# ScalarE takes the attention results out of their bank, and the side work of the second attention moves to other slots

## The chip, the cores and the metric

The kernel runs on one core of one Trainium2 chip. The metric is the device time of one execution in microseconds. Three runs of the kernel before took 744.89, 746.36 and 746.95 us, a median of 746.36.

## The reference

The input x has 2 batches of 1024 tokens with 128 features. Four blocks follow each other, each as x + layernorm(block(layernorm(x))), without learned scales:

```
a = softmax(causal(q k^T) / sqrt(8)) v   per head, 16 heads of 8;  a Wo + bo
f = (silu(x Wg^T) * (x Wu^T)) Wd^T       hidden 384, weights are integers / 127
a = softmax(q k^T * 128^-0.5) v          16 heads of 8, weights times (sigmoid(mask) > 0.5)
m = sum over 4 of 16 experts (2 of 4 groups) weighted by a sigmoid router, and 2 shared experts
```

All of it is in fp32; the hidden size of an expert is 128.

## The kernel before

There are four attentions, numbered 0 to 3: the causal one for batch 0 and batch 1, then the one without a mask for batch 0 and batch 1. Heads are worked on in 8 pairs. A pair of a causal attention has 9 chunks of scores, a pair of the other has 16; a chunk is 512 columns for both heads of the pair, so attentions 0 and 1 have 72 chunks and attentions 2 and 3 have 128. Attention 1 follows 0 without a break, and 3 follows 2; between 1 and 2 there is a break, since attention 2 needs the FFN of batch 0, its norms and new projections.

For each chunk k TensorE writes the scores into one of two pairs of banks (SB = 2), ScalarE takes the exp into one of six buffers of probabilities (RING = 6), GpSimd zeroes the upper triangle on the diagonal blocks of the causal ones, and TensorE multiplies the probabilities with the values into the bank O_BANK, bank 4. In its own order TensorE issues at step k the scores of chunk k + 2 and then the values of an older chunk: k - 2 in a causal attention; in the others, at every even k, those of the two chunks before. All results of a pair gather in O_BANK. VectorE's `evacuate` (L854) waits until the pair's values are done (`pv_done`), copies the bank into `o_all` (L860, 128x512 fp32), raises `o_taken`, and then spreads the values of the pair three further on (`load_v`, three buffers `v_cur`). The first values of the next pair wait for `o_taken`, and TensorE works in order.

Every engine has a hand-written order. Beside the chunks stand generators of side work: each yields the step at which its next piece may come. On TensorE and ScalarE the step is the chunk number k, and the piece comes after the chunk's own work; on VectorE `pair_at` turns k into a pair p of the attention, and all pieces of pair p come **before** its `evacuate`. Pieces whose step lies beyond the last chunk come after the attention. The tables L124 to L127 hold the steps: PROJECT (the output projection of the attention before, two halves), TURN (transposes for the FFN or the experts), ITEMS_AT (the six gate/up/down items of the FFN) and PREP (transposes, projections and the parts of q and k for the attention after).

In attention 1 the side work is that of batch 0: `project`, the residual with its norm (`residual_and_norm`, L751), the FFN, the next residual with its norm, and the preparation of attention 2. A norm needs 1/sqrt(var): either by a power on GpSimd (`ask_for_power` and `power_known`), or by 13 small steps on VectorE, a seed and three Newton steps (`inverse_deviation`, L715). `residual_and_norm` yields `pair_at` of k + 5, k + 9 and k + 14 between its pieces. In attention 1 all norms take Newton steps but the last, that of attention 2's input, which takes the power, and only after all eight pairs:

```
yield pair_at(i, k + 9)
moments(x[:, b * TB:(b + 1) * TB, :])
if by_power[1] and i == 1:
    yield PAIRS
inverse_deviation(by_power[1])
```

PREP[2] = 84 lies beyond the 72 chunks of attention 1, so transposes and projections for attention 2 all come after it. When the results of an attention are stored (SyncE: numerators to `ctxT`, GpSimd: denominators to `denT`), the next may overwrite `o_all`; the first copy of an attention waits for `ctx_stored` and `den_stored`. After attention 3 ScalarE loads the table for Silu (L665) and the experts' stage begins, with TensorE two gate and up products ahead.

Of the kernel before, what the change touches and what calls it, by code (L numbers as in the profile page):

```python
# [8 lines left out]
ACT = mybir.ActivationFunctionType  # L9
# [13 lines left out]
PAIRS = H // 2  # L23
# [24 lines left out]
CAUSAL = (True, False)  # L48
# [60 lines left out]
LAYER = [i // B for i in range(INSTANCES)]  # L109
BATCH = [i % B for i in range(INSTANCES)]  # L110
CHUNKS_OF = [PAIRS * len(score_chunks(CAUSAL[l])) for l in LAYER]
BASE = [sum(CHUNKS_OF[:i]) for i in range(INSTANCES + 1)]
# [6 lines left out]
NB = 3  # L119
GROUPS = ((0, 2), (2, 5), (5, 8))  # L120
AUG_STEP = 8
V_STEP = 4

PROJECT = {1: (14, 18), 2: (6, 10), 3: (13, 17)}  # L124
TURN = {1: (38, 40), 2: (32, 34), 3: (38, 40)}
ITEMS_AT = {1: 43, 2: 38}
PREP = {1: 25, 2: 84, 3: 84}  # L127
BOUND_AT, FLAG_AT = 16, 21
ROUTER_AT = 44
COMB_AT = 66  # L130
# [6 lines left out]
UP_SLOTS = {1: (0, 1, 3, 5, 7, 9), 2: (1, 3, 6, 9, 13, 16)}  # L137


def pair_at(i, k):  # L140
    return max(0, (k - LAG - 1) * PAIRS // CHUNKS_OF[i])


def build(nc, x_in, attn0_w, attn1_w, attn1_m, rows_in, consts_in, ffn_in, moe_in, router_in, pick_in, out):
    ctx = ExitStack()
    with ctx:
# [5 lines left out]
        def sem(*key):  # L152
            if key not in sems:
                sems[key] = ctx.enter_context(nc.semaphore("_".join(str(k) for k in key)))
            return sems[key]

        ps = ctx.enter_context(nc.psum_tensor("ps", [P, 8, HALF], F32))
# [4 lines left out]
        O_BANK = 4  # L162
# [53 lines left out]
        o_all = at("o_all", [P, PAIRS, HALF], F32, O_AT)  # L216
# [69 lines left out]
        STORES = NH2  # L286
# [114 lines left out]
        def _(pool):  # L401
            powers = [0]

            def inverse_deviation():
                powers[0] += 1
                pool.wait_ge(sem("var_ready"), powers[0])
                nc.gpsimd.tensor_tensor(rstd, v_eps, minus_half[:, :], ALU.pow).then_inc(sem("rstd_ready"), 1)  # L407
# [54 lines left out]
            def beside_second():  # L462
                yield LAG + 1
                store_heads(pool, 0, 1, denT, sem("den_stored"))
                yield PREP[2]
                inverse_deviation()
                split_k(2)

            nc.gpsimd.memset(kaug[:, :, :].rearrange("p h t -> p (h t)").bitcast(F32), ONES_BF16).then_inc(sem("aug_init"), 1)
# [32 lines left out]
        def _(act):  # L502
# [92 lines left out]
            def beside_last():  # L595
# [5 lines left out]
                yield ROUTER_AT + 5  # L601
                router_tanh(0, 6)

            def attention(i, side):
                turn = next(side, None)
                for k in range(CHUNKS_OF[i]):
                    g = BASE[i] + k
                    act.wait_ge(sem("scores_ready"), g + 1)
                    if g >= RING:

                        act.wait_ge(sem("pv_done"), g - RING + 1)
                    nc.scalar.activation(prob[:, g % RING, :, :], ps[:, 2 * (g % SB):2 * (g % SB) + 2, :], ACT.Exp,  # L612
                                         scale=SCALE[LAYER[i]]).then_inc(sem("exp_done"), 1)
                    if turn is not None and k >= turn:
                        turn = next(side, None)
                for _ in side:
                    pass

# [47 lines left out]
            for q in range(CHUNKS * EA + 1):  # L666
# [4 lines left out]
                c, n = item_of(q)  # L671
# [15 lines left out]
        def _(dve):  # L687
# [63 lines left out]
            def residual_and_norm(stage, b, k, i, by_power=(False, False), statistics=True):  # L751

                if statistics:
                    moments(xn[:, b * TB:(b + 1) * TB, :])
                inverse_deviation(by_power[0])
                yield pair_at(i, k + 5)
                add_scaled(b * TB)
                yield pair_at(i, k + 9)
                moments(x[:, b * TB:(b + 1) * TB, :])
                if by_power[1] and i == 1:  # L760
                    yield PAIRS
                inverse_deviation(by_power[1])
                yield pair_at(i, k + 14)
                apply_norm(stage, b)

            def true_maximum(i):
# [85 lines left out]
                    .then_inc(sem("v_loaded"), 1)  # L852

            def evacuate(i, p):  # L854
                if p == 0 and i:

                    dve.wait_ge(sem("ctx_stored"), 16 * STORES * i)
                    dve.wait_ge(sem("den_stored"), 16 * STORES * i)
                dve.wait_ge(sem("pv_done"), BASE[i] + (p + 1) * len(score_chunks(CAUSAL[LAYER[i]])))
                nc.vector.tensor_copy(o_all[:, p, :], ps[:, O_BANK, :]).then_inc(sem("o_taken"), 1)  # L860
                pair = PAIRS * i + p + 3
                if pair < PAIRS * INSTANCES and (pair // PAIRS == i or CHAINED[i]):
                    load_v(pair)
# [227 lines left out]
            def beside(i):  # L1091
                yield from project(i - 1, i)
                b = BATCH[i - 1]
                power = i == 2
                yield from residual_and_norm("ffn", b, PROJECT[i][1] + 2, i, (power, power))
                yield from feed_forward(i, ITEMS_AT[i])
                yield from residual_and_norm("attn1", b, ITEMS_AT[i] + UP_SLOTS[i][5] + 7, i, (power, True), statistics=False)
                yield from prepare(i + 1, PREP[i + 1], i)
                if not CHAINED[i]:
                    for p in range(3):  # L1100
                        load_v(PAIRS * (i + 1) + p)
# [133 lines left out]
        def _(pe):  # L1235
# [250 lines left out]
            def beside(i):  # L1486
                for h in range(NH2):
                    yield PROJECT[i][h]
                    project(i - 1, h)
# [149 lines left out]
```

## Time and profile before

| | |
|---|---|
| median of the runs | 746.36 us |
| the profiled execution | 745.45 us, its span 743.7 us |
| mean granted clock of TensorE | 0.946 |
| PE (TensorE) busy | 630.2 us, 85% |
| ACT (ScalarE) busy | 506.9 us, 68% |
| DVE (VectorE) busy | 389.9 us, 52% |
| POOL (GpSimd) busy | 241.3 us, 32% |

By time, an end being the last value product of the attention: attention 0 begins its exps at 33.94, attention 1 ends at 224.03, attention 2 begins its exps at 249.17, attention 3 ends its exps at 540.7, and the experts' stage runs to the end. In attention 1 (117 to 224 us) TensorE was busy for 94.12 of 107 us and ScalarE for 75.20; in attention 2 (249 to 404) 137.90 and 129.30 of 155; in attention 3 (404 to 541) 118.55 and 122.91 of 137.

How to read it: PE are the matmuls of TensorE and PEld its weight loads, SP is SyncE. "L860 DVE" is an instruction of line 860 on VectorE. A bracket at the end of a row in time order is the time for which the engine stood idle before it, and what released it; "issue" there means that the profile names no releaser. A wait for several semaphores is put down to the one that came last.

### The profile page before, as it was taken

How to read it: one execution, taken by the hardware profiler on the slowest of the kernel's cores; microseconds unless marked ns; L12 is line 12 of the kernel's file. 1: busy time of each engine (PE TensorE's matmuls, PEld its weight loads, DVE VectorE, ACT ScalarE, POOL GpSimd, SP SyncE). 2: the span in 40 equal slices, each digit the busy share in tenths (PEclk: the TensorE clock that was granted, in tenths of full speed). 3: DMA queues.
4: the chain of work that ended last, by engine and by line, in shares of the span. 5: the costliest groups of instructions: out<-in, count | busy, mean ns of one | idle time of the engine just before them, and what ended most of it. 6: DMA issues, size and time to landing. Idle time of an engine off the chain costs nothing.

```text
span 743.7 us, 11819 instructions
## 1 busy us (share of the span) xinstructions
PE 630.2 (85%) x4348; PEld 282.7 (38%) x4348; DVE 389.9 (52%) x935; ACT 506.9 (68%) x621; POOL 241.3 (32%) x270
## 2 busy tenths in 40 slices
PE   3399899689985578998998879799999999699994
PEld 1123333224433112331221213121167678478882
DVE  2852511674765652354340644920069976877573
ACT  2488799577673479678899868989954554335552
POOL 5452634222134010211200013330044754356563
PEclk9689999889997599999999989999999999989997
DMA  4230013300002510000010660000020000000000
GB/s 153 76 98 2 1 45 100 88 2 1 1 2 56 134 39 1 1 0 1 1 26 24 171 201 2 1 1 1 1 57 1 1 1 1 0 15 15 2 15 14
DMA packets 18580, 25.15 MB, mean 34 GB/s; under 512 B 3352, under 2 KB 10392, under 8 KB 18520
## 3 DMA queue, kind: packets, MB, share of 16 engines
q1 hardware_dynamic: 17016, 21.07, 9.9%
q0 software_dynamic: 640, 2.10, 1.0%
q10 hardware_dynamic: 864, 1.20, 0.7%
q8 instruction: 36, 0.59, 0.3%
q14 instruction: 24, 0.20, 0.1%
HBM read 6.40 MB, written 1.05 MB: 10 GB/s over the span
## 4 chain that ended last, share of the span: by engine, by line
PE 53%; issue 20%; DVE 11%; ACT 10%; POOL 4%; DMA 1%; DVEq 0%; POOLq 0%; ACTq 0%
PE ps L1342 18%; ACT prob L612 10%; PE ps L1317 10%; PE ps L1375 4%; PE ps L1377 4%; PE ps L1376 4%; PE ps L1413 2%; PE ps L1416 2%; PE ps L1414 2%; PE ps L1420 2%; PE ps L1270 1%; DVE h L935 1%; PE ps L1239 1%; DVE h L902 1%; POOL h_lo L426 1%
## 5 line engine op out<-in xcount | busy, mean ns | idle before, releaser
L612 ACT ACTIVATE prob<-ps 128x1024 f32<-128x1024 f32 x400 | 383.1, 1027 | 79.7 <-PE ps L1317 78.5
L1342 PE MATMUL ps<-prob,v_cur 128*32 128x256 f32 (+2 forms) x2304 | 242.8, 489 | 33.3 <-issue 30.6
L1317 PE MATMUL ps<-qaug,kaug 64*128 64x512 bf16 (+3 forms) x896 | 158.0, 375 | 42.4 <-DMA qaug<-shT 20.4
L426 POOL TENSOR_TENSOR h_lo<-h,h_hi 128x512 fp32r<-128x512 f32 x78 | 103.3, 1325 | 127.2 <-ACT h_hi L631 81.9
L1317 PEld LDWEIGHTS ps<-qaug,kaug 64*128 64x128 bf16 x896 | 38.5, 93 | 229.0 <-ACT prob L612 159.5
L446 POOL TENSOR_SCALAR_AFFINE_SELECT prob<-prob 128x256 f32<-128x256 f32 x128 | 55.7, 454 | 131.9 <-ACT prob L612 130.2
L860 DVE COPY o_all<-ps 128x512 f32<-128x512 f32 x32 | 22.1, 690 | 145.0 <-PE ps L1342 144.8
L624 ACT ACTIVATE gate_act<-ps 128x512 f32<-128x512 f32 x72 | 43.2, 601 | 73.8 <-PE ps L1377 73.7
L1342 PEld LDWEIGHTS ps<-prob,v_cur 128*32 128x32 f32 x2304 | 52.2, 109 | 108.1 <-issue 91.9
L1375 PE MATMUL ps<-xT_hi,moe_hi 128*128 128x512 f32 x144 | 58.0, 403 | 5.5 <-DVE h L902 4.8
L935 DVE TENSOR_TENSOR h<-gate_act,ps 128x512 f32<-128x512 f32 x72 | 49.3, 685 | 24.0 <-PE ps L1377 21.1
L631 ACT ACTIVATE h_hi<-h 128x512 fp32r<-128x512 f32 x72 | 45.1, 626 | 23.4 <-DVE h L902 19.3
L1377 PE MATMUL ps<-xT_hi,moe_lo 128*128 128x512 f32 x144 | 57.1, 397 | 0.0
L1376 PE MATMUL ps<-xT_lo,moe_hi 128*128 128x512 f32 x144 | 57.0, 396 | 0.0
L902 DVE TENSOR_TENSOR h<-h,ps 128x512 f32<-128x512 f32 x64 | 44.0, 688 | 15.2 <-PE ps L1420 14.0
L407 POOL TENSOR_TENSOR ln<-ln,minus_half 128x8 f32<-128x8 f32 x14 | 23.0, 1646 | 77.2 <-DVE ln L709 77.0
L1375 PEld LDWEIGHTS ps<-xT_hi,moe_hi 128*128 128x128 f32 x144 | 27.5, 191 | 15.4 <-DVE h L902 4.9
L321 POOL DMA_DIRECT2D denT<-o_all x8 | 4.9, 612 | 85.5 <-issue 85.2
L1416 PE MATMUL ps<-h_lo,moe_hi 128*128 128x512 f32 x72 | 30.3, 421 | 1.6 <-POOL h_lo L426 1.4
L433 POOL TENSOR_TENSOR moe_lo<-moe_raw,moe_hi 128x384 fp32r<-128x384 f32 x18 | 19.2, 1101 | 35.8 <-DVE moe_hi L974 35.8
L1377 PEld LDWEIGHTS ps<-xT_hi,moe_lo 128*128 128x128 f32 x144 | 27.3, 190 | 6.2
L1376 PEld LDWEIGHTS ps<-xT_lo,moe_hi 128*128 128x128 f32 x144 | 27.3, 190 | 6.0
(169 smaller groups left out, 688.5 us busy)
## 6 DMA issues: line engine op xcount, KB each, us to landing
kaug<-kpart SPq DMA_DIRECT2D x48, 96.0 KB
qaug<-qpart SPq DMA_DIRECT2D x48, 96.0 KB
moe_raw<-in_moe SPq DMA_DIRECT2D x18, 192.0 KB, 4.0
ctxT<-o_all SPq DMA_DIRECT2D x8, 256.0 KB, 3.4
denT<-o_all POOLq DMA_DIRECT2D x8, 256.0 KB, 4.7
kaug<-kpart SPq DMA_DIRECT2D x24, 64.0 KB
x<-in_x SPq DMA_DIRECT2D x2, 512.0 KB, 5.7
out<-x SPq DMA_DIRECT2D x4, 256.0 KB, 2.3
```

The costliest lines, as they stand in the source:

```text
L426: nc.gpsimd.tensor_tensor(h_lo[:, r, :], h_32[:, r, :], h_hi[:, r, :].bitcast(F32), ALU.subtract)\
L446: nc.gpsimd.affine_select(out=blk, in_=blk, pattern=[[0, 2], [1, P]], compare_op=ALU.is_ge, fill=0.0, base=0, channel_multiplier=-1)\
L612: nc.scalar.activation(prob[:, g % RING, :, :], ps[:, 2 * (g % SB):2 * (g % SB) + 2, :], ACT.Exp, scale=SCALE[LAYER[i]]).then_inc(sem("exp ...
L631: nc.scalar.activation(h_hi[:, r, :], h_32[:, r, :], ACT.Copy).then_inc(sem("hi"), 1)
L902: nc.vector.tensor_tensor(h_32[:, r, :], h_32[:, r, :], ps[:, bank, :], ALU.mult).then_inc(sem("h"), 1)
L935: nc.vector.tensor_tensor(h_32[:, r, :], gate_act[:, r, :], ps[:, UPS[m % 2], :], ALU.mult)\
L1317: last = nc.tensor.matmul(ps[:, buf + a, col:col + count], kaug[half, p, kt * P:(kt + 1) * P], qaug[half, p, first:first + count], start=T ...
L1342: last = nc.tensor.matmul(ps[j:j + VW, O_BANK, col:col + count], v_cur[:, (PAIRS * i + p) % 3, kt, a, :], prob[:, (BASE[i] + p * n + chunk ...
L1375: nc.tensor.matmul(out, l_hi, r_hi, start=start, stop=False)
L1376: nc.tensor.matmul(out, l_hi, r_lo, start=False, stop=False)
L1377: return nc.tensor.matmul(out, l_lo, r_hi, start=False, stop=stop)
L1416: nc.tensor.matmul(ps[:, DOWN, :], w_hi, h_lo[:, r, :], start=False, stop=stop).then_inc(sem("down"), 1)
```

## The change

ScalarE copies the results of all pairs of attentions 1 and 3, and of all but the last pair of attention 2; VectorE keeps the rest. ScalarE's copy of a pair stands behind its exp of the third chunk of the next pair, that of the last pair behind the last exp. It takes over the waits of VectorE's copy. VectorE's `evacuate` waits for `o_taken` instead and goes on with `load_v`.

In attention 1 the projections move from steps 14 and 18 to 16 and 20, the transposes from 38 and 40 to 36 and 38, the FFN from 43 to 41, and the preparation of attention 2 from 84 to 70, so that TensorE's transposes for it come at steps 70 and 71. The pieces of `residual_and_norm` there yield at k + 3, k + 6 and k + 10, and the last norm takes Newton steps within the attention in place of the power after it; GpSimd loses that power. Its split of k is still behind attention 1.

```diff
+TAKEN_BY_ACT = {0: (), 1: range(PAIRS), 2: range(PAIRS - 1), 3: range(PAIRS)}
-PROJECT = {1: (14, 18), 2: (6, 10), 3: (13, 17)}
-TURN = {1: (38, 40), 2: (32, 34), 3: (38, 40)}
-ITEMS_AT = {1: 43, 2: 38}
-PREP = {1: 25, 2: 84, 3: 84}
+PROJECT = {1: (16, 20), 2: (6, 10), 3: (13, 17)}
+TURN = {1: (36, 38), 2: (32, 34), 3: (38, 40)}
+ITEMS_AT = {1: 41, 2: 38}
+PREP = {1: 25, 2: 70, 3: 84}
...
-                yield PREP[2]
-                inverse_deviation()
+                yield PREP[2] + 6
                 split_k(2)
...
+            def take_results(i, p):
+                if p == 0:
+                    act.wait_ge(sem("ctx_stored"), 16 * STORES * i)
+                    act.wait_ge(sem("den_stored"), 16 * STORES * i)
+                act.wait_ge(sem("pv_done"), BASE[i] + (p + 1) * len(score_chunks(CAUSAL[LAYER[i]])))
+                nc.scalar.activation(o_all[:, p, :], ps[:, O_BANK, :], ACT.Copy).then_inc(sem("o_taken"), 1)
...
+                    if k >= n and k % n == 2 and k // n - 1 in TAKEN_BY_ACT[i]:
+                        take_results(i, k // n - 1)
                     if turn is not None and k >= turn:
                         turn = next(side, None)
+                if PAIRS - 1 in TAKEN_BY_ACT[i]:
+                    take_results(i, PAIRS - 1)
...
-                yield pair_at(i, k + 5)
+                one, two, three = (3, 6, 10) if i == 1 else (5, 9, 14)
+                yield pair_at(i, k + one)
                 add_scaled(b * TB)
-                yield pair_at(i, k + 9)
+                yield pair_at(i, k + two)
                 moments(x[:, b * TB:(b + 1) * TB, :])
-                if by_power[1] and i == 1:
-                    yield PAIRS
                 inverse_deviation(by_power[1])
-                yield pair_at(i, k + 14)
+                yield pair_at(i, k + three)
...
             def evacuate(i, p):
+                if p in TAKEN_BY_ACT[i]:
+                    dve.wait_ge(sem("o_taken"), PAIRS * i + p + 1)
+                else:
...
-                yield from residual_and_norm("attn1", b, ITEMS_AT[i] + UP_SLOTS[i][5] + 7, i, (power, True), statistics=False)
+                yield from residual_and_norm("attn1", b, ITEMS_AT[i] + UP_SLOTS[i][5] + 7, i, (power, power), statistics=False)
```

## Rows read from the trace of the kernel before

**Rows 1.** The page: TensorE's clock in 40 slices; the chain by engine.

```profile
PEclk9689999889997599999999989999999999989997
...
PE 53%; issue 20%; DVE 11%; ACT 10%; POOL 4%; DMA 1%; DVEq 0%; POOLq 0%; ACTq 0%
```

**Rows 2.** Waits: engine, line waited at, releaser; total us, times, longest.

```profile
PE ps L1342 <- issue: 30.6, 19, 5.8
...
DVE o_all L860 <- PE ps L1342: 144.8, 22, 14.3
```

**Rows 3.** Time order, ScalarE in attention 1: start us, duration us, instruction.

```profile
134.76 1.02 ACT L612 ACTIVATE prob<-ps 128x1024 f32<-128x1024 f32 x1 [3.21 <-PE ps L1317]
...
152.56 1.02 ACT L612 ACTIVATE prob<-ps 128x1024 f32<-128x1024 f32 x1 [5.76 <-PE ps L1317]
...
162.63 8.59 ACT L612 ACTIVATE prob<-ps 128x1024 f32<-128x1024 f32 x9 [0.53 <-PE ps L1317]
...
217.23 1.02 ACT L612 ACTIVATE prob<-ps 128x1024 f32<-128x1024 f32 x1 [2.27 <-PE ps L1317]
```

**Rows 4.** Time order, an end of a pair in attention 1 without side products.

```profile
159.86 0.86 PE L1342 MATMUL ps<-prob,v_cur 128*32 128x128 f32 x12
...
160.84 0.69 DVE L860 COPY o_all<-ps 128x512 f32<-128x512 f32 x1 [0.99 <-PE ps L1342]
```

**Rows 5.** Time order, between attention 1 and attention 2.

```profile
223.17 0.86 PE L1342 MATMUL ps<-prob,v_cur 128*32 128x128 f32 x12 [0.18 <-POOL prob L446]
...
225.00 1.67 POOL L407 TENSOR_TENSOR ln<-ln,minus_half 128x8 f32<-128x8 f32 x1 [1.97 <-DVE ln L709]
...
230.01 3.46 PE L1270 MATMUL ps<-xnT,aw 128*128 128x512 f32 x4
```

**Rows 6.** Time order, ScalarE in attention 2.

```profile
276.87 13.26 ACT L612 ACTIVATE prob<-ps 128x1024 f32<-128x1024 f32 x14 [4.26 <-PE ps L1317]
290.24 0.60 ACT L569 ACTIVATE xT_hi<-ps 128x512 fp32r<-128x512 f32 x1
290.74 1.93 ACT L612 ACTIVATE prob<-ps 128x1024 f32<-128x1024 f32 x2
293.95 0.60 ACT L569 ACTIVATE xT_hi<-ps 128x512 fp32r<-128x512 f32 x1 [1.28 <-PE ps L1239]
...
341.41 17.00 ACT L612 ACTIVATE prob<-ps 128x1024 f32<-128x1024 f32 x18 [2.15 <-PE ps L1317]
...
379.06 1.94 ACT L612 ACTIVATE prob<-ps 128x1024 f32<-128x1024 f32 x2 [0.68 <-PE ps L1317]
```

**Rows 7.** Time order, ScalarE in attention 3.

```profile
433.05 1.94 ACT L612 ACTIVATE prob<-ps 128x1024 f32<-128x1024 f32 x2 [7.26 <-PE ps L1317]
435.35 16.93 ACT L612 ACTIVATE prob<-ps 128x1024 f32<-128x1024 f32 x18 [0.36 <-PE ps L1317]
...
485.05 1.94 ACT L612 ACTIVATE prob<-ps 128x1024 f32<-128x1024 f32 x2 [2.64 <-PE ps L1317]
487.23 53.47 ACT L612 ACTIVATE prob<-ps 128x1024 f32<-128x1024 f32 x57 [0.24 <-PE ps L1317]
```

**Rows 8.** Time order, VectorE's side work in attention 1.

```profile
144.40 0.69 DVE L888 TENSOR_TENSOR xn<-ps,rows 128x512 f32<-128x512 f32 x1 [4.03 <-PE ps L1384]
...
161.57 2.29 DVE L734 TENSOR_SCALAR xn<-x,mv,ln 128x128 f32<-128x128 f32 x8
...
206.03 0.69 DVE L946 COPY xn<-ps 128x512 f32<-128x512 f32 x1 [1.36 <-PE ps L1426]
...
212.46 2.51 DVE L744 SCALAR_TENSOR_TENSOR x<-xn,ln,x 128x128 f32<-128x128 f32 x8
```

**Rows 9.** Time order, ScalarE where the experts' stage begins.

```profile
540.72 1.28 ACT L510 ACT_TABLE_LOAD   x1
542.01 0.20 ACT L510 ACTIVATE func_warm<-consts 1x1 f32<-1x1 f32 x1
542.75 0.60 ACT L624 ACTIVATE gate_act<-ps 128x512 f32<-128x512 f32 x1 [0.53 <-PE ps L1377]
```

More of the change, by code:

```diff
@@ L607, in attention @@
                     g = BASE[i] + k
+                    n = len(score_chunks(CAUSAL[LAYER[i]]))
                     act.wait_ge(sem("scores_ready"), g + 1)
@@ L854, in evacuate @@
             def evacuate(i, p):
[L855 to L860, printed above, removed]
+                if p in TAKEN_BY_ACT[i]:
+                    dve.wait_ge(sem("o_taken"), PAIRS * i + p + 1)
+                else:
+                    if p == 0 and i:
+                        dve.wait_ge(sem("ctx_stored"), 16 * STORES * i)
+                        dve.wait_ge(sem("den_stored"), 16 * STORES * i)
+                    dve.wait_ge(sem("pv_done"), BASE[i] + (p + 1) * len(score_chunks(CAUSAL[LAYER[i]])))
+                    nc.vector.tensor_copy(o_all[:, p, :], ps[:, O_BANK, :]).then_inc(sem("o_taken"), 1)
                 pair = PAIRS * i + p + 3
```

## The prediction

> **What bounds the kernel now.** I read the busy line of each engine, the chain that ended last, the waits, the costliest groups, and then the time order of ScalarE, TensorE and VectorE around each end of a pair of heads. No engine is full over the span. The chain belongs to TensorE for 53%, and to "issue" for 20%: time in which an engine stood still and nothing that the profile names held it [rows 1]. The granted clock drops in some slices [rows 1], and each drop follows a stretch in which TensorE had little to do.
>
> The waits say where "issue" is: the value products (L1342) stood 30.6 us in 19 places, up to 5.8 us at once, while VectorE waited 144.8 us in 22 places for those same products before its copy L860 [rows 2]. So of 32 copies VectorE was early for 22, and for the others it came late with other work still ahead of it in its order. One copy takes 0.69 us [rows 4]. The first products of a pair wait for the copy of the pair before, TensorE works in order, and the scores behind them wait too: two score tiles later ScalarE is empty. ScalarE's idle time before its next exp is therefore what a late copy cost.
>
> **Late copies of attention 1.** An undisturbed end leaves ScalarE idle 0.53 us (at 162.63). Three ends left 3.21, 5.76 and 2.27 us [rows 3], together 11.24, so 11.24 - 3 x 0.53 = 9.65 us over the normal. After each the clock is at the lower level (1.2 GHz) and the next exps come with gaps; I estimate 2.5 us for them, from the share of half clock in that part of the clock line [rows 1]. Gross gain 12.1 us.
>
> What ScalarE's copies cost here: the closest operation in the trace, ScalarE's copy of a 128x512 tile out of PSUM, takes 0.60 us, and the exp behind it starts 0.50 us after it (290.24 and 290.74 [rows 6]). In this attention the copy also waits: it stands after the third exp of the next pair, and the last value products (0.86 us) end about 0.3 us later than that exp. Worked through once: products end at P (159.86 + 0.86 [rows 4]); VectorE's copy was over 0.81 us later (160.84 + 0.69 [rows 4]), ScalarE's would be over at P + 0.65. The product side gains 0.2, but nine exps of 0.955 (8.59 / 9 [rows 3]), the wait of 0.3 and the copy of 0.6 make a period of 9.5 us, where it is now 9.05 (8.59 less its overlap, plus 0.53 [rows 3]). So 0.45 us per end at five of seven ends, 2.25 us; at the two ends inside the FFN, where TensorE is the bound, nothing. Ends of the range: 0 and 1.1 us each (wait of a whole 0.86 us group, less the overlap). The input transposes for attention 2 now run before its last products, 1.2 us. Net 12.1 - 2.25 - 1.2 = 8.65, and I take 8.5.
>
> Is VectorE's chain in time at the new slots? From the bias add of the second half at 144.40 to the end of the normalized input at 161.57 + 2.29 it takes 19.5 us now; without two copies of 0.69 and the wait of 0.99 it is 17.1, and its first half is there 1.15 us sooner, after 15.95. TensorE needs 16 steps from that projection (step 20) to the first transposes (step 36): 16 x 0.955 and twice 0.9 for the longer period at an end, 17.1, of which some 0.3 lie before the bias add, so 16.8 [rows 3, 4, 8]. Margin 0.8 us. For the last norm: from 206.03 to the end of the residual at 212.46 + 2.51 are 8.9 us, then moments about 2.3, Newton 2.65 (13 small steps of about 0.2) and half of the normalization, 15.0 in all, against 16.8 for TensorE's 16 steps to step 70 [rows 8]. Margin 1.8 us. So the earlier slots hold, narrowly.
>
> **From attention 1 to 2.** The last products end at 224.03; then come copy, variance, the power on GpSimd (1.67), normalization, eight transposes, and the first key product starts at 230.01, 6.0 us later [rows 5]. Afterwards the norm (with Newton steps on VectorE) and the transposes lie inside attention 1. What stays is ScalarE's copy (0.65) and the first copy of the transposed input (0.60): product at P + 1.35. Gain 4.6. If the clock stays high, both key products save some 1.3 us more (3.46 us for the four at half clock [rows 5]); I take half, 5.2. GpSimd only loses one power; its split of k was behind attention 1 and stays there. The stores and loads on SyncE's and GpSimd's queues wait for the same results as now, and keep their order.
>
> **Attention 2**, by the idle times of ScalarE [rows 6]: end 0 leaves 4.26, less the copy 0.4 = 3.85; end 1: the wait of 1.28 before the second half of the FFN input goes, less what the copy shifts, 0.95; end 2: the copy falls into ScalarE's idle time beside the FFN, 0; end 3: 2.15 - 0.45 = 1.7; end 5: 0.68 - 0.5 = 0.2. Ends 4 and 6 were on time: there exps follow each other without a gap (18 in 17.00 us), and the copy costs its 0.5 each. The last stays with VectorE. Net 5.7.
>
> **Attention 3** [rows 7]: end 0 leaves 7.26, the largest stall: + 0.36 for slow clock after it, - 0.5 = 7.1. End 3: 2.64 - 0.5 = 2.1. Ends 1, 2, 4, 5 and 6 were on time (57 exps in 53.47 us, across three ends): - 2.4. The last copy now stands ahead of the load of the Silu table (1.28 us, begun while TensorE still worked [rows 9]). The last products end some 1.1 us after the last exp and the copy takes 0.6, so the table comes 1.7 us later; TensorE's two gate and up products in hand hide about half of it, and ScalarE had 0.53 us to spare before its first gate [rows 9]: - 0.8. Ends: 0 and - 1.7. Net 6.0.
>
> The rows show the first activation directly behind the 1.28 us load, at 542.01 [rows 9]. The Trainium skill (ScalarE: Activation LUTs, What ACT_TABLE_LOAD costs) counts a drain of 1.38 us on top of a load. No drain stands in this trace; by that rule the gain would be an estimated 1.4 us smaller.
>
> **Sum.** 8.5 + 5.2 + 5.7 + 6.0 = 25.4 us. The profiled execution took 745.45 us (span 743.7), 0.9 below the median of the runs. 745.45 - 25.4 = 720.05; on the median's scale **721 us**. With the ends of the costs (copies at nothing or 1.1, end of attention 3 at 0 or 1.7, clock kept or not) it lies at 716 to 727.
>
> **Rivals.**
> *VectorE's chain takes the place of its copies.* The margins of 0.8 and 1.8 us are worked out from spans in which VectorE also shared its time with others. If the chain runs as long as now, TensorE stands at steps 36 and 70 for the normalized input instead, and the 8.5 us of attention 1 come back: 745.45 - 16.9 + 0.9 = 729. For it: the small margins; against it: VectorE's 144.8 us of waiting in 22 places [rows 2] are 6.6 us each, so it has room elsewhere.
>
> *Takes cost more.* If each of the 23 copies costs 1.0 us instead of the mean 0.36 (8.3 us in all above), the gain is 10.7 us: 736. For it: the order of ScalarE's work is fixed, and in the FFN parts products of the pair stand behind side products. Against it: in attentions 2 and 3 the old products end before the third exp does.
>
> *Slower: ScalarE's queue blocks.* A copy that waits holds all later exps, TensorE then has no probabilities, and its products are what the copy waits for at the next end. Place: every take; price per take in attention 1 the value group and the copy, 0.86 + 0.60 = 1.46, in attentions 2 and 3 one exp of 0.94 more, 2.40 [rows 4, 6, 7]: 8 x 1.46 + 15 x 2.40 = 47.7 us against 25.4 + 8.3 = 33.7 us gross, so 14 us slower, some 760. It decides from 33.7 / 23 = 1.47 us per take. Against it: two score tiles are ready when the take starts. The Trainium skill (PSUM — Partial Sum Buffer, Engine vs sequencer instructions) has ScalarE's queue strictly in order. That is the premise of this rival; the trace agrees with it, as ScalarE stood 1.28 us before a copy of the FFN input while a score tile was due [rows 6].
>
> *It doesn't free TensorE.* The values of a pair are still spread by VectorE behind the same place (three buffers). If that took over as the wait, only the 5.2 us would be gained and the copies paid: 745.45 - 5.2 + 8.3 + 0.8 + 0.9 = 750. Against it: it would need VectorE to be late by two pairs, 18 us, and the longest idle time behind a late copy is 7.26 [rows 7].
>
> **How the numbers follow.** Forecast (716 to 727) 0.60; better than that 0.05; VectorE's chain (727 to 733) 0.19; dearer takes 0.09; blocked queue 0.04; not freed 0.03. The range 714 to 733 holds the first, the chain and part of the better ones, 0.82. Within 0.3% (2.2 us) no measurement of this kernel tells a change from none: faster 0.93, same 0.02, slower 0.05.
>
> **What would show it.** In the profile of the changed kernel: L1342 after "issue" falls from 30.6 us to about 10, with none over 1.5 us in attentions 2 and 3; ScalarE's copy at 0.60 us x 23; its idle before the exps named above gone; ends of pairs in attention 1 without side work 9.5 us apart; the key product 1.4 us after the last products of attention 1; the first Silu input half a table load later. Wrong: waits of the transposes for the normalized input over 1 us at the new slots (VectorE's chain), or exps regularly more than 1.2 us late behind a copy (dearer takes, blocked queue). A time over 733 would say that the copies on ScalarE cost more than read here; under 714, that the clock gave back more.

## The result, and the profile after

The changed kernel took a median of 717.38 us in 4 runs (715.46 to 717.94), the kernel before 746.65 us in 4 runs taken with them. The ratio is 0.9607, interval 0.9582 to 0.9632: 29 us faster. The forecast was 721 with a range of 714 to 733. The profiled executions are 745.45 before and 717.61 after, so the traces have to account for 27.84 us.

L1356 in the new file is L1342 of before (value products), L1331 is L1317 (scores), L609 is ScalarE's copy, L874 VectorE's, L620 the exp. The page of after, with the clock line and the chain that answer to [rows 1]:

```profile
PEclk9689999999998799999999999999999999899997
...
PE 49%; ACT 17%; issue 16%; DVE 14%; POOL 3%; DMA 1%; DVEq 0%; POOLq 0%; ACTq 0%
```

"issue" has fallen from 20% to 16% of the chain, and ScalarE has come up from 10% to 17%: where TensorE stood for a late copy, the chain now runs through the exps. The slices below 9 at 130 to 167 and at 428 to 446 us, inside attentions 1 and 3 of before, have gone; those around the beginning of attentions 0 and 2 have stayed. ScalarE's copies as a group (count; busy us, mean ns; idle us before them) and the waits (total us, times, longest), which answer to [rows 2]:

```profile
L609 ACT ACTIVATE o_all<-ps 128x512 f32<-128x512 f32 x23 | 13.8, 601 | 11.7 <-PE ps L1356 11.7
```

```profile
DVE o_all L874 <- PE ps L1356: 60.0, 9, 13.7
...
DVE v_cur L861 <- ACT o_all L609: 28.4, 6, 9.6
...
ACT o_all L609 <- PE ps L1356: 11.7, 9, 2.9
...
PE ps L1356 <- issue: 6.5, 14, 0.6
```

The stall of the value products is 6.5 us in 14 places, the longest 0.6, where it was 30.6 in 19 with 5.8. VectorE was early for all nine copies that it has kept, and waits 28.4 us in six places for copies of ScalarE. ScalarE itself waited before 9 of its 23 copies, 11.7 us in all.

The stages, each cut at the first exp or the last value product of an attention in the two profiled executions (us), beside the terms that the prediction gave:

| | before | after | gained | predicted |
|---|---|---|---|---|
| up to attention 1 | 117.61 | 118.07 | -0.46 | - |
| attention 1, first exp to last products | 106.42 | 97.91 | 8.51 | 8.5 |
| to the first exp of attention 2 | 25.14 | 18.76 | 6.38 | 5.2 |
| attention 2, to the first exp of 3 | 155.38 | 149.30 | 6.08 | 5.7 |
| attention 3, first exp to last products | 137.27 | 129.66 | 7.61 | 6.8 |
| from there to the end | 201.88 | 202.15 | -0.27 | -0.8 |

Up to attention 1 the code is the same in all kernels of this document; that stretch took 116.58 to 118.07 us in their profiled executions, so the -0.46 lies within what the same code does by itself.

ScalarE in attention 1 of after, in time order (start us, duration us; in brackets the idle time before it and what ended it), against [rows 3]:

```profile
130.72 0.60 ACT L609 ACTIVATE o_all<-ps 128x512 f32<-128x512 f32 x1 [0.54 <-PE ps L1356]
131.21 6.52 ACT L620 ACTIVATE prob<-ps 128x1024 f32<-128x1024 f32 x7
...
141.11 0.60 ACT L609 ACTIVATE o_all<-ps 128x512 f32<-128x512 f32 x1 [0.64 <-PE ps L1356]
...
151.16 0.60 ACT L609 ACTIVATE o_all<-ps 128x512 f32<-128x512 f32 x1 [0.59 <-PE ps L1356]
151.65 8.35 ACT L620 ACTIVATE prob<-ps 128x1024 f32<-128x1024 f32 x9
162.62 0.60 ACT L609 ACTIVATE o_all<-ps 128x512 f32<-128x512 f32 x1 [2.62 <-PE ps L1356]
...
197.74 0.60 ACT L609 ACTIVATE o_all<-ps 128x512 f32<-128x512 f32 x1 [1.23 <-PE ps L1356]
198.23 8.35 ACT L620 ACTIVATE prob<-ps 128x1024 f32<-128x1024 f32 x9
207.04 0.60 ACT L609 ACTIVATE o_all<-ps 128x512 f32<-128x512 f32 x1 [0.46 <-PE ps L1356]
```

The idle times of 3.21, 5.76 and 2.27 at ends 0, 1 and 6 (end 0 is the end of pair 0) are gone, and at ends without side work nine exps stand behind a copy without a gap. But the copy at 162.62 waited 2.62 us. The next view says why: TensorE and VectorE around step 36, with the end of an undisturbed pair (against [rows 4]) and VectorE's chain (against [rows 8]).

```profile
142.38 1.16 PE L1398 MATMUL ps<-aw,ctxT 128*128 128x128 f32 x8
...
143.64 0.69 DVE L902 TENSOR_TENSOR xn<-ps,rows 128x512 f32<-128x512 f32 x1 [4.75 <-PE ps L1398]
...
150.25 0.86 PE L1356 MATMUL ps<-prob,v_cur 128*32 128x128 f32 x12
...
151.85 0.64 PE L1356 MATMUL ps<-prob,v_cur 128*32 128x256 f32 x8 [0.42 <-issue]
...
159.64 2.13 DVE L746 TENSOR_SCALAR xn<-x,mv,ln 128x128 f32<-128x128 f32 x8
...
160.81 0.66 PE L1253 MATMUL ps<-consts,xn 128*128 128x128 f32 x4 [1.50 <-DVE xn L746]
```

The products end at 151.11, the copy (151.16 above) is over at 151.76, and the next products start at 151.85: 0.65 us from the products to the end of the copy, as worked out beforehand. At 160.81 the transposes of the normalized input (L1253) have stood 1.50 us for VectorE: the earlier slots are too early at step 36. The granted clock stayed at 1.00 through this stall (159.30 to 165.00).

The break, against [rows 5]:

```profile
211.50 2.55 DVE L746 TENSOR_SCALAR xn<-x,mv,ln 128x128 f32<-128x128 f32 x8
...
212.88 0.66 PE L1253 MATMUL ps<-consts,xn 128*128 128x128 f32 x4
...
214.69 1.29 PE L1356 MATMUL ps<-prob,v_cur 128*32 128x256 f32 x20
...
216.52 1.08 ACT L505 ACTIVATE xnT<-ps 128x512 f32<-128x512 f32 x2
...
217.17 1.99 PE L1284 MATMUL ps<-xnT,aw 128*128 128x512 f32 x4 [1.18 <-ACT xnT L505]
```

The key products start 1.19 us after the last value products (215.98), where it was 6.0, and the four take 1.99 us instead of 3.46. The same two stretches, attention 1 and the break, by windows (us, busy time and count of each engine, granted clock), after and then before:

```profile
118.07:215.98 97.91, 91.15 (x960) 37.09 (x955) 63.48 (x193) 76.23 (x88) 28.18 (x68) 1.00 0.13 37
215.98:234.75 18.77, 6.77 (x31) 3.64 (x30) 13.12 (x16) 6.94 (x13) 7.82 (x5) 0.82 0.41 105
```

```profile
117.61:224.03 106.42, 93.54 (x952) 36.84 (x947) 60.93 (x179) 74.59 (x81) 28.72 (x68) 0.94 0.12 34
224.03:249.17 25.14, 10.16 (x38) 5.70 (x38) 16.34 (x27) 6.56 (x12) 9.53 (x6) 0.68 0.31 78
```

The clock column (after PE, PEld, DVE, ACT and POOL) reads 1.00 instead of 0.94 in attention 1, and 0.82 instead of 0.68 in the break.

### The profile page after: what moved, and what is told of

Its sections match the earlier page's. It is cut to its first block, busy times and chain, and to the rows that moved or that the text cites. A ratio compares the mean times of both kernels' runs of the same rounds, so it can differ in the third digit from the quotient of the medians.

```text
span 715.9 us, 11831 instructions
## 1 busy us (share of the span) xinstructions
PE 622.3 (87%) x4348; PEld 281.9 (39%) x4348; DVE 379.5 (53%) x923; ACT 515.7 (72%) x644; POOL 238.8 (33%) x269
## 3 DMA queue, kind: packets, MB, share of 16 engines
HBM read 6.40 MB, written 1.05 MB: 10 GB/s over the span
## 4 chain that ended last, share of the span: by engine, by line
PE 49%; ACT 17%; issue 16%; DVE 14%; POOL 3%; DMA 1%; DVEq 0%; POOLq 0%; ACTq 0%
ACT prob L620 16%; PE ps L1356 15%; PE ps L1331 8%; PE ps L1389 5%; PE ps L1391 4%; PE ps L1390 4%; PE ps L1427 2%; PE ps L1430 2%; PE ps L1428 2%; PE ps L1434 2%; DVE h L949 2%; DVE h L916 1%; PE ps L1284 1%; PE ps L1253 1%; DVE denT L1137 1%
## 5 line engine op out<-in xcount | busy, mean ns | idle before, releaser
L620 ACT ACTIVATE prob<-ps 128x1024 f32<-128x1024 f32 x400 | 382.4, 1035 | 44.8 <-PE ps L1331 44.0
L1356 PE MATMUL ps<-prob,v_cur 128*32 128x256 f32 (+2 forms) x2304 | 237.6, 479 | 9.9 <-issue 6.5
L1331 PE MATMUL ps<-qaug,kaug 64*128 64x512 bf16 (+3 forms) x896 | 157.1, 371 | 46.9 <-ACT prob L620 21.5
L1331 PEld LDWEIGHTS ps<-qaug,kaug 64*128 64x128 bf16 x896 | 38.8, 93 | 230.8 <-ACT prob L620 174.2
L1356 PEld LDWEIGHTS ps<-prob,v_cur 128*32 128x32 f32 x2304 | 51.7, 108 | 81.7 <-issue 67.4
L408 POOL TENSOR_TENSOR ln<-ln,minus_half 128x8 f32<-128x8 f32 x13 | 21.4, 1645 | 73.5 <-DVE ln L721 73.3
L874 DVE COPY o_all<-ps 128x512 f32<-128x512 f32 x9 | 6.2, 691 | 60.0 <-PE ps L1356 60.0
L896 DVE RECIPROCAL denT<-denT 128x512 f32<-128x512 f32 x6 | 20.1, 3349 | 16.1 <-DMA denT<-o_all 16.1
```

Source lines behind the costliest of these rows:

```text
L1331: last = nc.tensor.matmul(ps[:, buf + a, col:col + count], kaug[half, p, kt * P:(kt + 1) * P], qaug[half, p, first:first + count], start=T ...
L1356: last = nc.tensor.matmul(ps[j:j + VW, O_BANK, col:col + count], v_cur[:, (PAIRS * i + p) % 3, kt, a, :], prob[:, (BASE[i] + p * n + chunk ...
```

## The experiments

Line numbers shift by a few between these kernels; the names in the rows say which is which. Stage times below are cut as in the table above.

**The copies alone.** The slots, the power and PREP as before, only the 23 copies moved:

```diff
-PROJECT = {1: (16, 20), 2: (6, 10), 3: (13, 17)}
-TURN = {1: (36, 38), 2: (32, 34), 3: (38, 40)}
-ITEMS_AT = {1: 41, 2: 38}
-PREP = {1: 25, 2: 70, 3: 84}
+PROJECT = {1: (14, 18), 2: (6, 10), 3: (13, 17)}
+TURN = {1: (38, 40), 2: (32, 34), 3: (38, 40)}
+ITEMS_AT = {1: 43, 2: 38}
+PREP = {1: 25, 2: 84, 3: 84}
...
```

> The changed kernel with its copies on ScalarE, but with the slots, the power on GpSimd and the late preparation of the kernel before. Theory: the late copies were the larger cost, so attentions 2 and 3 keep their gain (6.1 and 7.3 us in the two profiles) and attention 1 keeps some 10 of its own, while the break between attentions 1 and 2 keeps nothing: 746.65 - 24 = 723 us. Rival (the slots are what freed attention 1): only attentions 2 and 3 gain, 733 us. Rival (the higher granted clock is the gain, whatever freed it): no part by itself gives more than its share, 732.

718.72 us, ratio 0.9652 (0.9628 to 0.9676): some 26 of the 29 us. Attention 1 takes 94.27 us, 12.15 less than before and 3.64 less than with the whole change; the break stays at 24.84. So the copies brought more than was expected of them, in attention 1 above all, and the new slots took some of it back. The 12.15 is read against one execution of the kernel before; the same code of attention 1 took 104.48 us, 1.94 less, in another (the last experiment but one): its pairs 1, 2 and 7, those behind late copies, took 13.71, 16.43 and 8.99 us there. By pairs, from one last value product to the next (us; pair 0 is the same in all):

| pair of attention 1 | 1 | 2 | 3 | 4 | 5 | 6 | 7 |
|---|---|---|---|---|---|---|---|
| before | 15.28 | 15.31 | 9.12 | 14.30 | 19.78 | 9.64 | 10.47 |
| copies alone | 11.57 | 9.30 | 9.31 | 14.28 | 19.78 | 9.54 | 7.98 |
| whole change | 10.47 | 10.05 | 11.46 | 16.83 | 18.29 | 9.31 | 8.98 |

With the new slots pairs 1 to 3 take 1.80 us more than with the copies alone (the stall at step 36 is in pair 3), the FFN pairs 4 and 5 1.06 more, and pairs 6 and 7 together 0.77 more: 1.00 in pair 7, where the transposes of attention 2 now stand.

**The slots alone**, all copies on VectorE; the projections stay at 14 and 18:

```diff
-TAKEN_BY_ACT = {0: (), 1: range(PAIRS), 2: range(PAIRS - 1), 3: range(PAIRS)}
+TAKEN_BY_ACT = {0: (), 1: (), 2: (), 3: ()}
...
-PROJECT = {1: (16, 20), 2: (6, 10), 3: (13, 17)}
+PROJECT = {1: (14, 18), 2: (6, 10), 3: (13, 17)}
```

> The changed kernel with all copies on VectorE again, with its new slots but for the projections, which stay at 14 and 18 (at 16 and 20 VectorE would wait for a product that stands behind its own copy). Theory: the break still shrinks by 6 us, but ends 5 and 6 of attention 1 come some 4 us late each, since VectorE has the last residual and the Newton steps ahead of them: 748 us, within 3 of the kernel before. Rival (the slots are the gain): 730 to 735.

742.91 us, 0.9971 (0.9953 to 0.9988): some 2 us faster, where a small loss was forecast. The break falls by 7.12 to 18.02 us, but attention 1 grows by 3.02 to 109.44. Its value products, in time order on TensorE, show where:

```profile
203.17 0.39 PE L1331 MATMUL ps<-qaug,kaug 64*128 64x512 bf16 x2
207.72 1.08 PE L1356 MATMUL ps<-prob,v_cur 128*32 128x256 f32 x8 [4.16 <-issue]
```

VectorE's copy of pair 5 now stands behind the moments and Newton steps of the norm over the FFN's result (203.00 to 206.93 on VectorE), and the products of pair 6 wait 4.16 us for it: from pair 5's last product to pair 6's are 14.05 us, where it was 9.64. End 6, for which as much delay was forecast, was on time (pair 7 took 8.73 us instead of 10.47). So the two parts of the change belong together: of the 7.1 us that the earlier norm saves behind the attention, 4.4 are lost in front of a copy, unless the copy is on another engine.

**The change without its early preparation** (norm and transposes of attention 2 after attention 1 again, with the power):

```diff
-PREP = {1: 25, 2: 70, 3: 84}
+PREP = {1: 25, 2: 84, 3: 84}
...
-                yield PREP[2] + 6
+                yield PREP[2]
+                inverse_deviation()
...
+                if by_power[1] and i == 1:
+                    yield PAIRS
...
```

> The changed kernel with the preparation of attention 2 after attention 1 again, and its last norm by a power there. Theory: the break is 6.4 us longer, attention 1 ends 1.2 us sooner without the transposes: 717.4 + 5.2 = 722.6 us. Rival (the break got shorter for other reasons, as clock or copies): 718 to 719.

721.74 us, 0.9707 (0.9675 to 0.9738). The break is 24.44 us instead of 18.76, attention 1 is 1.00 shorter. The preparation alone is worth 5.7 less 1.0 by the stages (the two intervals allow 3 to 12 us), and of attention 1's 3.64 only that 1.00 belongs to it: the rest comes with the other new steps.

**The price of a copy on ScalarE**: 21 of the 23 copies done twice in a row (the first into the next pair's place, which is overwritten later).

```diff
+                if p < PAIRS - 1:
+                    nc.scalar.activation(o_all[:, p + 1, :], ps[:, O_BANK, :], ACT.Copy)
                 nc.scalar.activation(o_all[:, p, :], ps[:, O_BANK, :], ACT.Copy).then_inc(sem("o_taken"), 1)
```

> ScalarE makes 21 of its 23 copies twice (the second target is the next pair's place, overwritten later). Theory: its time at an end is on the path in attentions 2 and 3 (13 ends at 0.5 us) and at five ends of attention 1, hidden beside the FFN: 717.4 + 9 = 726.5 us. Rival (a blocked queue, TensorE empty behind each copy): 1.5 us or more an end, 749. Rival (copies lie in idle time of ScalarE): under 720.

725.83 us, 0.9733 (0.9699 to 0.9767). The difference of the ratios is 0.0126 of 746, 9.4 us, or 0.45 per copy (0.3 to 0.6 by the two intervals). ScalarE at the first end of attention 3:

```profile
408.03 0.60 ACT L610 ACTIVATE o_all<-ps 128x512 f32<-128x512 f32 x1
408.50 0.62 ACT L611 ACTIVATE o_all<-ps 128x512 f32<-128x512 f32 x1
408.98 15.13 ACT L622 ACTIVATE prob<-ps 128x1024 f32<-128x1024 f32 x16
```

Instructions of ScalarE follow each other 0.47 to 0.48 us after the start of a copy of 0.60, and no idle time stands between copy and exp. So the idea that ScalarE had spare time everywhere falls. A doubled copy does not wait a second time, so the rival of the blocked queue is decided with the waits of the changed kernel: 11.7 us over 23 takes (copies on ScalarE) are 0.5 each, with the copy itself not quite 1.0, and it needed 1.47. The Trainium skill (PSUM — Partial Sum Buffer, Engine vs sequencer instructions) has ScalarE's queue strictly in order; the trace agrees, as the copy at 162.62 above waited 2.62 us with the exps behind it. All eight takes of attention 1 waited, by 0.46 to 0.64 us at four of the ends; of the 15 in attentions 2 and 3 only the very last did, 1.19 us. So the blocked queue exists, at the price of a wait of half a microsecond at most ends. It cost more at the end of attention 1: there ScalarE waited 2.89 us for the last products, with the transposed input of attention 2 behind its copy (the first of the two copies at 216.52 above).

**Old slots, but the early preparation kept:**

```diff
-PROJECT = {1: (16, 20), 2: (6, 10), 3: (13, 17)}
-TURN = {1: (36, 38), 2: (32, 34), 3: (38, 40)}
-ITEMS_AT = {1: 41, 2: 38}
+PROJECT = {1: (14, 18), 2: (6, 10), 3: (13, 17)}
+TURN = {1: (38, 40), 2: (32, 34), 3: (38, 40)}
+ITEMS_AT = {1: 43, 2: 38}
```

> The changed kernel with projections, transposes and FFN of attention 1 at the old steps (14, 18; 38, 40; 43); copies on ScalarE, Newton steps and the preparation at step 70 stay. Theory: the new steps cost attention 1 some 2.6 us (96.9 us with the late preparation, 94.3 with all old steps), so it takes 95.3 us with the transposes inside, at most 97 if VectorE's last norm is late for step 70, and the break stays at 18.8: 715 to 716.5 us. Rival (the new steps are what lets the norm be ready at step 70): attention 1 stands there for 3 us or more, 718 to 721.

717.02 us, 0.9622 (0.9591 to 0.9654), within the noise of the whole change and between the two forecasts. In attention 1 the rival held: it takes 98.78 us, as the stall has moved from step 36 to step 70. In the profiled execution (716.42 us) the stretch from the last products of attention 3 to the end, whose code is the same, took 200.07 us instead of 202.15; without that it would lie in the rival's range. TensorE and VectorE at step 70:

```profile
210.54 2.18 DVE L746 TENSOR_SCALAR xn<-x,mv,ln 128x128 f32<-128x128 f32 x8
...
211.75 0.66 PE L1253 MATMUL ps<-consts,xn 128*128 128x128 f32 x4 [1.94 <-DVE xn L746]
```

The last pair takes 12.49 us instead of 8.98, 3.51 more for a stall of 1.94: behind it the granted clock was 0.69 (211.70 to 214.00) and 0.67 (214.00 to 217.00), where the whole change has 1.00. So the two steps' shift of the FFN buys the norm's readiness at step 70, and its price is 1.06 us in the FFN pairs and, with the projections at 16 and 20, the stall at step 36.

**Only the projections back at 14 and 18:**

```diff
-PROJECT = {1: (16, 20), 2: (6, 10), 3: (13, 17)}
+PROJECT = {1: (14, 18), 2: (6, 10), 3: (13, 17)}
```

> The changed kernel with the projections in attention 1 at steps 14 and 18 again, all else as changed. Theory: VectorE's chain behind the projection starts two steps sooner, the 1.5 us for which the transposes of step 36 waited for the normalized input go, and end 3 comes at 43.0 us from the start of attention 1 instead of 44.5; the whole 716 us. Rival (another chain holds step 36): end 3 stays at 44.5.

716.84 us in one run; attention 1 takes 96.75 us, 1.16 less. At step 36 the stall is gone:

```profile
156.51 2.44 DVE L746 TENSOR_SCALAR xn<-x,mv,ln 128x128 f32<-128x128 f32 x8
...
158.91 0.66 PE L1253 MATMUL ps<-consts,xn 128*128 128x128 f32 x4
```

VectorE's chain begins two steps sooner and TensorE's transposes stand where they stood, so the norm's first half is there at 157.7 and TensorE comes at 158.91.

**The last copy of attention 3 back to VectorE**, so that nothing stands ahead of the Silu table:

```diff
-TAKEN_BY_ACT = {0: (), 1: range(PAIRS), 2: range(PAIRS - 1), 3: range(PAIRS)}
+TAKEN_BY_ACT = {0: (), 1: range(PAIRS), 2: range(PAIRS - 1), 3: range(PAIRS - 1)}
```

> The changed kernel with the last copy of attention 3 on VectorE again. By the prediction the table load stands 1.7 us earlier and the experts' stage gains 0.8 us. Rival: TensorE's two products in hand hide the load, and the time from the last products to the end, 201.88 before and 202.15 after the change, moves by 0.3 us or less.

717.08 us in one run; from the last products to the end 201.83 us, against 202.15 with the whole change. By this total the rival held that the load is hidden. The rows say more. First the whole change, then this kernel (against [rows 9]):

```profile
513.78 0.60 ACT L609 ACTIVATE o_all<-ps 128x512 f32<-128x512 f32 x1 [1.19 <-PE ps L1356]
514.39 1.28 ACT L510 ACT_TABLE_LOAD   x1
515.69 0.20 ACT L510 ACTIVATE func_warm<-consts 1x1 f32<-1x1 f32 x1
515.80 1.05 ACT L636 ACTIVATE gate_act<-ps 128x512 f32<-128x512 f32 x2
...
622.06 1.05 PE L1497 MATMUL ps<-consts,denT 128*32 128x128 f32 x8 [2.19 <-DVEq L1075]
```

```profile
512.41 1.28 ACT L510 ACT_TABLE_LOAD   x1
...
514.43 0.60 ACT L636 ACTIVATE gate_act<-ps 128x512 f32<-128x512 f32 x1 [0.53 <-PE ps L1391]
...
620.95 1.58 PE L1497 MATMUL ps<-consts,denT 128*32 128x128 f32 x8 [2.75 <-DVEq L1075]
```

Counted from the last value products (513.71 and 513.51), the first gate comes at 2.09 with ScalarE's copy and at 0.92 without. The 4th comes at 7.19 against 6.31, the 37th at 96.63 against 95.71: a delay of 0.9 us that nothing takes back for 95 us. Then TensorE waits for the routing of the second batch (L1075 and L1080), and its clock falls to the lower level in places that are not the same in the two: with ScalarE's copy the granted clock was 0.54 from 613.45 to 617.20 and 0.50 from 624.00 to 627.40, without it 0.83 from 617.60 to 623.30 and 0.50 from 623.30 to 628.00. The eight products of L1497 took 1.05 us with the copy and 1.58 without, and at the 43rd gate it is 120.03 against 120.13. So the delay was real and about as large as the prediction's 0.8; whether the whole loses it stays open. From the 37th to the 43rd gate the same code took 21.85 to 24.71 us in the profiled kernels. From the last products to the end, six executions with this copy on ScalarE took 200.07 to 203.07 us and five without 201.41 to 202.20, 201.8 on average for both; a term of 0.8 us is not told apart there. In the last experiment below, which also leaves this copy to VectorE, the 43rd gate came at 119.29, still 0.74 ahead of the whole change.

**One late copy by itself**: the kernel before, with only the first copy of attention 3 on ScalarE, where a stall of 7.26 us stood [rows 7].

```diff
+TAKEN_BY_ACT = {0: (), 1: (), 2: (), 3: (0,)}
```

> The kernel before with one thing changed: ScalarE makes the first copy of attention 3. Theory (ScalarE's idle time behind a late copy is its price): attention 3 takes 130.5 us instead of 137.3 (7.26 us idle and 0.36 of slow clock less the copy), no other stretch moves: ratio 0.991. Rival (the wait comes back at the next thing that VectorE owes TensorE, the transposes of step 38): 135 us or more.

738.28 us, 0.9917 (0.9896 to 0.9938), which is 6.2 us of 746. Attention 3 takes 130.88 us instead of 137.27. Against the forecast another stretch moved too: attention 1, whose code is that of before, took 104.48 us in this execution instead of 106.42; the other stretches agree within 0.4 us.

```profile
421.21 0.60 ACT L610 ACTIVATE o_all<-ps 128x512 f32<-128x512 f32 x1
421.69 17.05 ACT L621 ACTIVATE prob<-ps 128x1024 f32<-128x1024 f32 x18
439.69 3.77 ACT L621 ACTIVATE prob<-ps 128x1024 f32<-128x1024 f32 x4 [0.95 <-PE ps L1334]
```

The pair behind that end shrinks from 23.23 to 15.79 us. The next grows from 18.83 to 19.88 (its own copy, still on VectorE, now starts 1.12 us after the last product, at 437.47, where it started 0.07 after it; ScalarE then stands 0.95). So ScalarE's idle time before the exp is indeed what a late copy cost, and moving this one copy of 0.60 us to another engine is worth 6.4 us of attention 3.

**Each copy where it is cheaper**: projections at 14 and 18. In attentions 2 and 3 ScalarE keeps only the copies for which VectorE was late before, and that of end 1 of attention 3, for which it became late in the experiment above; those of the other ends, on time by [rows 6, 7], go back to VectorE, and so does the last of attention 1. The other seven of attention 1 stay on ScalarE.

```diff
-TAKEN_BY_ACT = {0: (), 1: range(PAIRS), 2: range(PAIRS - 1), 3: range(PAIRS)}
+TAKEN_BY_ACT = {0: (), 1: range(PAIRS - 1), 2: (0, 1, 2, 3, 5), 3: (0, 1, 3)}
...
-PROJECT = {1: (16, 20), 2: (6, 10), 3: (13, 17)}
+PROJECT = {1: (14, 18), 2: (6, 10), 3: (13, 17)}
```

> The changed kernel with projections of attention 1 at 14 and 18, and with VectorE copying again at the ends where it is in time: the last of attention 1, ends 4 and 6 of attention 2, ends 2, 4, 5, 6 and 7 of attention 3. Theory: a copy on ScalarE costs 0.40 us where exps follow each other without a gap, so 0.8 us in attention 2 and 1.6 in attention 3; the break gets 1.2 us shorter, since ScalarE takes the transposed input before the last products end; attention 1 gains 1.2 as with early projections alone: 717.4 - 4.8 = 712.6 us. Rival (once VectorE has copies again, its side work behind them comes late elsewhere): 716 or more.

711.93 us in 5 runs (710.32 to 711.96), 0.9554 (0.9536 to 0.9572): faster than both kernels, some 4 us under the whole change by the ratios. In the profiled executions attention 1 is 1.21 us shorter than with the whole change, the break 1.23, attention 2 0.79, attention 3 1.25 and the rest 0.74. The break is shorter because ScalarE has no copy to wait for: it took the transposed input at 210.90 and 212.13, before the last products ended at 213.32, and the key products follow those directly. The waits, and ScalarE at the end of attention 3:

```profile
DVE o_all L874 <- PE ps L1356: 125.6, 17, 14.3
...
PE ps L1356 <- issue: 6.7, 14, 0.6
```

```profile
479.38 27.26 ACT L620 ACTIVATE prob<-ps 128x1024 f32<-128x1024 f32 x29
506.65 1.28 ACT L510 ACT_TABLE_LOAD   x1
```

VectorE was early for all 17 copies that it has, and the value products stand no longer than with 23 copies on ScalarE. The last 29 exps run without a copy between them, and the table load follows the last exp directly.

## Why the prediction held, and where its steps missed

The cause was right, and shown: the copies alone bring 26 of 29 us, one copy alone 6.4 of its attention, and the stall of L1342 was what the rows put it down to. In the two attentions without moved slots the terms came out within 0.4 us. What the pair behind each end gained (us):

| end | 0 | 1 | 2 | 3 | 4 | 5 | 6 |
|---|---|---|---|---|---|---|---|
| attention 2, predicted | 3.85 | 0.95 | 0 | 1.7 | -0.5 | 0.2 | -0.5 |
| measured | 3.84 | 1.15 | 0.00 | 1.69 | -0.42 | -0.09 | -0.31 |
| attention 3, predicted | 7.1 | -0.48 | -0.48 | 2.1 | -0.48 | -0.48 | -0.48 |
| measured | 7.44 | -0.48 | -0.11 | 1.98 | -0.50 | -0.39 | -0.40 |

These were read from ScalarE's idle time before the exp, less a copy's price. What missed:

- **The margin at step 36** (0.8 us predicted) was -1.5: the prediction's own sign for VectorE's chain, a wait of over 1 us for the normalized input, is there. The time that VectorE needs was put at 15.95 us from the bias add to the first half of the normalized input; from 143.64 to the transposes at 160.81 it took 17.17. Its Newton steps were the main part: the steps of 0.17 us took 0.27 to 0.41 in several places, and the stretch from the moments of the first norm to its last Newton step 5.67 instead of 4.95 us. VectorE and GpSimd of after, in time order, show what they met:

```profile
147.70 0.17 DVE L738 SCALAR_TENSOR_TENSOR ln<-ln 128x8 f32<-128x8 f32 x1
147.89 0.76 POOL L447 TENSOR_SCALAR_AFFINE_SELECT prob<-prob 128x256 f32<-128x256 f32 x2 [0.66 <-ACT prob L620]
147.90 0.41 DVE L739 SCALAR_TENSOR_TENSOR ln<-ln 128x8 f32<-128x8 f32 x1
...
148.34 0.32 DVE L737 TENSOR_TENSOR ln<-ln 128x8 f32<-128x8 f32 x1
```

GpSimd's two instructions zero the upper triangle. The step before them took 0.17 us, the two that ran beside them 0.41 and 0.32. Of the 91 small steps of this kind in the trace of after, 24 took over 0.25 us, and all 24 ran beside a GpSimd instruction; 13 that touched one stayed short, and of the 54 that met none, not one took longer. So the steps met GpSimd at the new slots; what the two engines share is not shown.

The other half of the miss is TensorE's time, put at 17.1 us less 0.3 for what lies ahead of the bias add, so 16.8. The projection itself (1.16 us, at 142.38) lies ahead of it, and TensorE was at step 36 after 15.67. This is the rival of VectorE's chain at one of its two places. It cost 1.2 us net (by the one run with early projections), not the 8.5 at which that rival was priced: the chain was 1.5 us late, not as late as the old copies, and the clock did not fall behind it.
- **The margin at step 70** (1.8 us predicted) was nearly gone: the first half of xn was done at about 212.8 (211.50 and half of 2.55), TensorE's transposes came at 212.88. The old slots showed what lies beyond it: a stall of 1.94 us there, and 3.51 with the lower clock behind it.
- **Attention 1's 8.5 us came out as 8.51 by luck: errors cancelled.** The copies were worth 12.15 net where 12.1 - 2.25 = 9.85 had been put, the transposes cost 1.0 (1.2), and the new steps cost 2.64 where nothing had been put. The pairs behind the three late ends alone gave 12.2 us with their copies paid. The term that was too dear is the copy's price at an undisturbed end: 0.45 forecast, 0.19 to 0.26 measured (pair 3 at 9.31 against 9.12 with the copies alone, pair 6 of the whole change at 9.31 against 9.05), and nothing at end 5 (9.54 against 9.64). Worked again from the rows of after: the nine exps behind a copy took 8.35 us, not the 8.59 of [rows 3], the copy overlapped the exp behind it by 0.1, and its wait was 0.46 instead of 0.3. Chance has a second part: with the 104.48 us that the same code of before took in the run with one copy, the gain would read 6.57.
- **The clock in the break.** Half of 1.3 us was taken for the key products; all of it came, 3.46 to 1.99: the granted clock was 1.00 (2.4 GHz) from 215.98 to 219.20, where before it was 0.54 from 229.60 to 233.50. With the key product at 1.19 after the last value products (1.35 predicted) the break gave 6.38 instead of 5.2.
- **The end of attention 3.** The load came 1.8 us later by the rows (1.7 predicted), and the first gate 1.2 us later, nearly a whole load where half of one had been named. Of this 0.9 us are left from the 4th to the 37th gate; the sum does not show them, as told above.
- **The Trainium skill's drain** (ScalarE: Activation LUTs, What ACT_TABLE_LOAD costs), by which the gain would have been 1.4 us smaller: the load at 514.39 is over at 515.67 and the first activation starts at 515.69. The trace shows no drain beside the 1.28 us, and the measurement decides.

The other rivals fell: dearer takes by 0.45 us per added copy against 1.0, the blocked queue by a wait and copy of not quite 1.0 us per take against 1.47, and a TensorE that is not freed by its stall, which went from 30.6 to 6.5 us. What the forecast missed in sum, 2.4 us in the profiled executions (27.84 against 25.4), is the break (1.2), attention 3 before its end (0.8), attention 2 (0.4) and the end term (0.5), less the 0.46 by which attention 1 began later.

## What to carry to other kernels

A copy that frees a bank of a busy engine is priced by where it stands in its own engine's order, not by its duration: read the idle time of the engine that starves two steps later, and put the copy on the engine whose order reaches that point in time, for each place separately. Where side work is moved, count the chain between the producing and the consuming instruction from the start of the producer on both engines, and use its longest measured steps, with the other engines at work: here a margin of 0.8 us on a 16 us chain was none.

## What the runs showed that was not expected

- ScalarE copies 128x512 fp32 out of PSUM in 0.60 us, VectorE in 0.69. The next instruction of ScalarE starts 0.48 us after the copy does, and in attention 3, at ends that had been on time, a copy cost 0.39 to 0.50 us of the pair (0.11 at one of the five).
- Small VectorE steps on 128x8 in attention 1 took 0.17 us or, at the same line, up to 0.41 (L739 at 147.90), and longer only beside GpSimd: each of the 24 steps over 0.25 us in the trace of after overlaps a GpSimd instruction, and each of the 14 in that of before.
- TensorE's clock kept its higher level through 1.2 us without work (215.98 to 217.17). In the kernel before TensorE had 4.05 us without work in all at the same place (224.03 to 229.60), and the four key products behind it took 3.46 us at a granted clock of 0.54.
- A delay of 0.9 us stood for 95 us of the experts' stage. Behind it lies one stretch, from the 37th to the 43rd gate, in which the same code took 21.85 to 24.71 us from kernel to kernel.
